# One mask instruction for two chunks, and both batches in one pass of the experts' first layer

## What was changed

One DVE instruction now masks two neighbouring chunks. It stands 1.5 beats behind the pair sums of the odd one, and PE's wait for it counts pairs of chunks. In the experts' first layer, the normalized tokens are transposed batch by batch, so that both batches lie side by side in the free dimension on the same 64 partitions. One matmul for each expert then works on 256 tokens instead of two matmuls on 128 each, and one activation reads 256 columns. The tiles `hid` hold experts 0 to 3 and 4 to 7 of both batches, instead of one batch each. The router's logits take two matmuls instead of one.

```diff
@@
-MASK_AT = 3
+MASK_AT = 1.5
@@
-    xn_t = sb("xn_t", [128, T])
+    xn_t = sb("xn_t", [C, 2 * T])
@@
-    hid = [prob[:, :, :, :].rearrange("t a b j -> t (a b) j"), prob_t[:, :, :, :].rearrange("t a b j -> t (a b) j")]
+    hid = [tile[:, :, :, :].rearrange("t a b j -> t (a b j)").rearrange("t (e n) -> t e n", e=E // 2)
+           for tile in (prob, prob_t)]
@@ -808,19 +809,23 @@
                 yield from prepare(pair, d)
 
         def mask(pair, c):
+
             dve.wait_ge(dense_e_ready, BEATS * pair.n + c + 1)
-            V.scalar_tensor_tensor(ew[:, c % EW_RING, 2 * T:4 * T], ew[:, c % EW_RING, 0:2 * T], CHOSEN,
-                                   ew[:, c % EW_RING, 2 * T:4 * T], ALU.is_gt, ALU.mult).then_inc(dense_w_ready, 1)
+            both = ew[:, (c - 1) % EW_RING:(c - 1) % EW_RING + 2, :]
+            V.scalar_tensor_tensor(both[:, :, 2 * T:4 * T], both[:, :, 0:2 * T], CHOSEN, both[:, :, 2 * T:4 * T],
+                                   ALU.is_gt, ALU.mult).then_inc(dense_w_ready, 1)
 
         def dense(pair):
-            for c in range(BEATS - MASK_AT):
-                yield c + MASK_AT
-                mask(pair, c)
+            for c in range(1, BEATS, 2):
+                if c + MASK_AT < BEATS:
+                    yield c + MASK_AT
+                    mask(pair, c)
 
         def tail(pair):
-            for c in range(BEATS - MASK_AT, BEATS):
-                yield c + MASK_AT - BEATS
-                mask(pair, c)
+            for c in range(1, BEATS, 2):
+                if c + MASK_AT >= BEATS:
+                    yield c + MASK_AT - BEATS
+                    mask(pair, c)
 
         def nothing(pair):
             return iter(())
@@ -1147,19 +1152,18 @@
             A.activation(b_rstd0[:, :], b_log[:, :], ACT.Exp, scale=-0.5).then_inc(b_root_ready, 1)
             yield BACK["xn_copy"]
             act.wait_ge(xn_tr, count)
-            A.copy(xn_t[:, :], px[:, 1, 0:128]).then_inc(xn_t_ready, 1)
+            A.copy(xn_t[:, :], px[0:C, 1, 0:2 * T]).then_inc(xn_t_ready, 1)
             yield BACK["gap_e"]
             act.wait_ge(gap_ready, count)
             A.activation(gap_e[:, :], gap[:, :], ACT.Exp).then_inc(gap_e_ready, 1)
             yield BACK["hid"]
-            for p in range(2):
-                for a in range(2):
-                    act.wait_ge(hid_mm, 4 * done + 2 * p + a + 1)
-                    for i in range(4):
-                        e = 4 * a + i
-                        last = A.activation(hid[p][:, e, :], px[:, a, HID * i:HID * i + HID], ACT.Gelu,
-                                            bias=b1_sb[:, e:e + 1])
-                    last.then_inc(hid_ready, 1)
+            for q in range(4):
+                act.wait_ge(hid_mm, 4 * done + q + 1)
+                for i in range(2):
+                    e = 2 * q + i
+                    last = A.activation(hid[e // 4][:, e % 4, :], px[:, q % 2, 2 * T * i:2 * T * i + 2 * T], ACT.Gelu,
+                                        bias=b1_sb[:, e:e + 1])
+                last.then_inc(hid_ready, 1)
             A.preload_act_table_set("natural_log_exp_and_others")
             yield BACK["store"]
             hold(act, out_ready, count)
@@ -1268,7 +1272,7 @@
         def product(pair, c):
             d, k = divmod(c, CHUNKS)
             u, i = divmod(c, QUAD)
-            hold(pe, dense_w_ready, BEATS * pair.n + c + 1)
+            hold(pe, dense_w_ready, BEATS // 2 * pair.n + c // 2 + 1)
             if i == 0:
                 hold(pe, tab_loaded[u % TAB_RING], 16 * (QUADS // TAB_RING) * pair.n + 16 * (u // TAB_RING) + 16)
             if k == 0 and positive(DENSE * pair.n + d):
@@ -1408,25 +1412,28 @@
             last.then_inc(z_mm, 1)
             yield BACK["xn_tr"]
             hold(pe, xn_ready, count)
-            TR(px[:, 1, 0:128], xn[:, :, :].rearrange("t p c -> t (p c)"), ident[:, :]).then_inc(xn_tr, 1)
+            for p in range(2):
+                last = TR(px[0:C, 1, T * p:T * p + T], xn[:, p, :], ident[:, :])
+            last.then_inc(xn_tr, 1)
             yield BACK["logit"]
             hold(pe, xn_t_ready, count)
-            M(px[:, 0, 0:2 * E], xn_t[:, :], wr_sb[:, :], start=True, stop=True).then_inc(logit_mm, 1)
+            for p in range(2):
+                last = M(px[:, 0, E * p:E * p + E], xn_t[:, T * p:T * p + T], wr_sb[0:C, 0:E], start=True, stop=True)
+            last.then_inc(logit_mm, 1)
             yield BACK["hid"]
             hold(pe, gap_ready, count)
-            for p in range(2):
-                for a in range(2):
-                    if p == 1:
-                        hold(pe, hid_ready, 4 * done + a + 1)
-                    for i in range(4):
-                        last = M(px[:, a, HID * i:HID * i + HID], w1_sb[lanes(p), 4 * a + i, :], xn_t[lanes(p), :],
-                                 start=True, stop=True)
-                    last.then_inc(hid_mm, 1)
+            for q in range(4):
+                if q >= 2:
+                    hold(pe, hid_ready, 4 * done + q - 1)
+                for i in range(2):
+                    last = M(px[:, q % 2, 2 * T * i:2 * T * i + 2 * T], w1_sb[0:C, 2 * q + i, :], xn_t[:, :],
+                             start=True, stop=True)
+                last.then_inc(hid_mm, 1)
             yield BACK["y"]
             hold(pe, hid_ready, 4 * count)
             for p in range(2):
                 for e in range(E):
-                    last = M(px[:, p, C * e:C * e + C], hid[p][:, e, :], w2_sb[:, e, :], start=True, stop=True)
+                    last = M(px[:, p, C * e:C * e + C], hid[e // 4][:, e % 4, T * p:T * p + T], w2_sb[:, e, :], start=True, stop=True)
             last.then_inc(y_mm, 1)
 
         def nothing(pair):
```

## The computation

```python
# product-key memory: 16 best sub-keys on either side, then the 16 best of their 256 sums
scores, idx = top_k(sim, 16)
score = scores[0][..., :, None] + scores[1][..., None, :]
final_scores, pk_idx = top_k(score.reshape(b, n, 8, 256), 16)
final_scores = softmax(final_scores)
k = einsum('bnhk,bnhkd->bnhd', final_scores, keys_table[ind])
v = einsum('bnhk,bnhkd->bnhd', final_scores, values_table[ind])
...
# experts
for e in range(8):
    h = gelu(einsum('bsd,dh->bsh', xn, W1[e]) + b1[e], approximate=False)
    y_e = einsum('bsh,hd->bsd', h, W2[e]) + b2[e]
    y = y + y_e * w_full[..., e, None]
```

## Baseline

| | |
|---|---|
| time, median of three runs | 21713.81 us (21707.2 to 21727.85) |
| the profiled execution's own time | 21716.98 us |
| span of the profile | 21715.2 us |
| mean granted TensorE clock | 0.758 |
| PE busy | 12875.3 us (59%), 67936 instructions |
| DVE busy | 10151.4 us (47%), 43072 instructions |
| ACT busy | 8712.9 us (40%), 23491 instructions |
| POOL busy | 8180.2 us (38%), 8223 instructions |

### Its profile

How to read it: one execution, slowest core, us unless ns; L and a number is a source line. 1 busy time by engine, 2 the same in 40 slices (tenths; PEclk the granted TensorE clock), 3 DMA queues, 4 the chain that set the end, 5 groups by cost and what they waited for, 6 DMA issues and landing times.

```text
span 21715.2 us, 277117 instructions
## 1 busy us (share of the span) xinstructions
PE 12875.3 (59%) x67936; PEld 9014.6 (42%) x67936; DVE 10151.4 (47%) x43072; ACT 8712.9 (40%) x23491; POOL 8180.2 (38%) x8223
## 2 busy tenths in 40 slices
PE   4555565556655665656555566656655565656556
PEld 3444444434444444434444444434444444434444
DVE  4445444444454544545444444444454444545443
ACT  2433444434444443334433444334444343434434
POOL 3333333343333334333333333343433334333332
PEclk7777777777777777777777777777777777777777
DMA  1111111111111111111111111111111111111111
GB/s 50 51 51 53 51 51 51 51 52 50 52 51 52 51 51 51 52 50 51 51 52 52 51 52 51 50 52 51 52 51 52 51 51 52 52 51 52 51 51 44
DMA packets 595742, 1109.74 MB, mean 51 GB/s; under 512 B 183249, under 2 KB 200145, under 8 KB 594001
## 3 DMA queue, kind: packets, MB, share of 16 engines
q0 software_dynamic: 262144, 537.40, 9.7%
q1 hardware_dynamic: 314192, 547.90, 8.7%
q10 hardware_dynamic: 17696, 4.46, 0.1%
HBM read 1084.90 MB, written 4.19 MB: 50 GB/s over the span
## 4 chain that ended last, share of the span: by engine, by line
PE 39%; issue 25%; another core or an unknown queue 15%; DVE 10%; ACT 9%; DVEq 2%; ACTq 0%; POOL 0%; POOLq 0%
PE p_d L1276 10%; PE p_g L1320 8%; PE p_s L1263 5%; ACT ew L1025 4%; PE p_f L1246 3%; PE p_s L1265 3%; ACT gath L1067 2%; DVE ew L812 2%; PE p_x L1429 2%; ACT prob L1112 1%; PE p_x L1369 1%; DVE top_i L665 1%; PE p_f L1232 1%; PE p_x L1422 1%
## 5 line engine op out<-in xcount | busy, mean ns | idle before, releaser
L554 POOL DMA_INDIRECT gath<-in_table,idx x8192 | 8163.3, 996 | 13365.9 <-PE p_g L1320 6803.0
L1025 ACT ACTIVATE ew<-p_s 128x512 f32<-128x512 f32 x8192 | 4790.5, 604 | 10625.6 <-remote 5963.7
L1276 PE MATMUL p_d<-ew,tab 128*128 128x256 f32 x16384 | 5500.5, 420 | 2128.2 <-ACT dense_t_sb L1030 1198.6
L812 DVE SCALAR_TENSOR_TENSOR ew<-ew 128x256 f32<-128x256 f32 x8192 | 3332.4, 422 | 7173.3 <-issue 3804.3
L1263 PE MATMUL p_s<-mov,pair_sel 128*128 128x512 f16 x8192 | 3427.3, 419 | 3380.3 <-issue 2559.3
L1276 PEld LDWEIGHTS p_d<-ew,tab 128*128 128x128 f32 x16384 | 2787.4, 212 | 3441.0 <-issue 2681.1
L1067 ACT ACTIVATE gath<-gath,kv_w 128x128 f32<-128x128 f32 x8192 | 2865.1, 408 | 0.0
L1263 PEld LDWEIGHTS p_s<-mov,pair_sel 128*128 128x128 f16 x8192 | 876.9, 107 | 4169.0 <-issue 3972.9
L1265 PE MATMUL p_s<-mov,pair_sel 128*128 128x256 f16 x8192 | 2420.2, 295 | 94.5 <-issue 92.1
L1320 PE MATMUL p_g<-gath,ident 128*128 128x256 f32 x8192 | 2046.0, 394 | 2.3 <-issue 2.2
L1320 PEld LDWEIGHTS p_g<-gath,ident 128*128 128x128 f32 x8192 | 1608.5, 199 | 285.2 <-issue 52.0
(11 more groups left out here) (230 smaller groups left out, 13707.2 us busy)
## 6 DMA issues: line engine op xcount, KB each, us to landing
tab<-in_dense_t SPq DMA_DIRECT2D x2048, 256.0 KB
gath<-in_table,idx POOLq DMA_INDIRECT x8192
xin<-in_x SPq DMA_DIRECT2D x64, 128.0 KB
out<-h_out ACTq DMA_DIRECT2D x64, 64.0 KB
row_consts<-in_rows SPq DMA_DIRECT2D x1, 548.0 KB, 4.4
w_sb<-in_w SPq DMA_DIRECT2D x1, 512.0 KB, 5.7
w_sb<-in_w ACTq DMA_DIRECT2D x1, 256.0 KB, 4.7
gath<-in_wqpk_t SPq DMA_DIRECT2D x1, 256.0 KB, 5.4
```

What stands on the lines that cost most here:

```text
L554: G.indirect_dma_start(out=gath[:, slot, k, :], out_offset=None, in_=table[:, :], in_offset=bass.IndirectOffsetOnAxis(ap=idx[pair.par][:, ...
L812: V.scalar_tensor_tensor(ew[:, c % EW_RING, 2 * T:4 * T], ew[:, c % EW_RING, 0:2 * T], CHOSEN, ew[:, c % EW_RING, 2 * T:4 * T], ALU.is_gt, ...
L1025: A.activation(ew[:, c % EW_RING, :], p_s[c % PS_RING][:, :], ACT.Exp).then_inc(dense_e_ready, 1)
L1276: last = M(p_d[:, 0:2 * T], tab[:, u % TAB_RING, i, :], ew[:, c % EW_RING, 2 * T:4 * T], start=(k == 0), stop=(k == CHUNKS - 1))
```

## On the chip

Run time stayed within half a per cent, up by 0.44%.

The kernel with the change takes 21809.32 us (median of 8 runs, 21769.48 to 21840.34), the kernel before 21715.68 us beside it (8 runs, 21680.39 to 21727.85). The ratio is 1.0044, with a 95% interval of 1.0033 to 1.0054. The change makes the kernel slower by 0.44%, which is 94 us or 1.5 us per pair of batches.

What follows compares the result with a forecast made beforehand. Between gather stretches DVE was taken to set the pace, with GpSimd waiting for its indices. Masks 5 us, experts 0 to 1, minus 1 to 2 for stalls: about 4 us per pair, 250 us; 21,460 us predicted, between 21,200 and 21,740.

Steps and rivals of the forecast that it cites:

- How a pair runs: Pair of 339 us: DVE work saved between gather stretches moves the next gathers forward; saved during gathers, it is worth nothing.
- DVE's saving: Mask instructions: two masks (844 ns) become one of about 690, saving 9.9 us per pair; about half counts, 5 us.
- The price of the nearer place: Odd chunk masked 1.5 beats behind instead of 3: DVE stands still sooner when ACT does, costing 1 to 2 us.
- The experts' part: Experts' first layer: eight activations of 256 columns replace sixteen of 128; ACT saves 2 to 3 us, 0 to 1 counted.
- the copy that the forecast took as a guide: Experts' first layer on ACT: a copy of 256 columns takes 371 ns, against 383 ns per activation of 128.
- The sum: All terms together: about 4 us saved per pair, 64 x 4 = 250 us over the run.
- strongest way to the other side: Selection: ACT's exponentials hold DVE; later index list costs 2 us more than shorter masks save; 21,840 us; slower 0.16.

## Afterwards

### Why the prediction was wrong

The forecast was 21,460 us and faster; the kernel takes 21,809 us and is 0.44% slower. The main cause is the place of the doubled mask. The change moved it from 3 to 1.5 beats behind the pair sums of the odd chunk (2.5 behind those of the even one). With the whole change kept and the mask put back at 3 beats (4 for the even chunk), the kernel takes 0.9698 of the time before, against 1.0044: 11.7 us of the 339 us of a pair.

For what follows: GpSimd issues a pair's 128 gathers in eight units of 16. It waits before the first unit for DVE's indices, and before the third, fifth and seventh for PE's sums, which free the slots.

- **How a pair runs: right in outline.** The forecast took the pair as stretches with gathers, in which work saved on DVE is worth nothing, and stretches between them, at whose end GpSimd waits for DVE's indices or PE's sums. From before to after, the wait for the indices grows by 2.0 us per pair, that before the fifth unit by 0.5 and the gathers themselves by 1.1, and the wait before the third unit shrinks by 1.9. But what the engines get done during the gathers does count: with each chunk's own mask at 1.5 beats, 13.7 chunks pass during the third and fourth unit in place of 7.0, and the next wait is 45.5 us in place of 52.9.
- **DVE's saving: the right size for one instruction, the wrong size for the kernel.** Two masks of 422 ns became one of 692, as estimated. The forecast counted half of the saving, 5 us per pair. By two kernels that differ only in merging, it is worth 2.3 us with the pair of chunks at 1.5 beats (two single masks 1.0150, one doubled 1.0082, times 339 us), and 8.9 us at 3 beats (0.9898 and 0.9636). In each case the two kernels ran on different chips and are compared by their ratios. In the change the masks take 497 us less over the run, and DVE's waits in front of them 1646 us more.
- **The price of the nearer place: the step that failed.** For the odd chunk's mask at 1.5 instead of 3 beats behind (the forecast says behind its product, but the distance is to its pair sums) it took off "one beat of lost work at a stall", 1 to 2 us per pair, from no row. Two single masks placed where the doubled one stands, with no other edit, cost 1.50%, 5.1 us per pair. DVE then meets ACT's exponential of the odd chunk before it is done, and it runs in order, so the selection behind the mask waits too. Inside the wait for the indices, the waits of the masks that ACT ended are 0.8 us per pair before, 3.9 in the change and 0.9 with its mask at 3 beats. The indices come 2.0 us later per pair than before, although DVE has less to do. The total of such waits is no measure of the loss: it goes from 2935 us to 6098 in the change, but it is 5795 with each chunk's own mask at 1.5 beats, and that kernel is 0.2% faster than before (0.9978). The selection accounts for about 2 of the 5.1 us; how the rest comes about was not isolated.
- **What was overlooked.** The forecast priced the indices alone. Most of the 11.7 us by which the place of the mask decides lies at the next wait of GpSimd, for the last head's sum, before its third unit: 12.9 us per pair before, 11.0 after, 2.8 with the mask at 3 beats. The experts' second layer stands in front of this sum in PE's stream and takes 29.9 us per pair before, 20.5 after and 6.2 with the mask at 3 beats. It works as a switch. With the doubled mask at 2.25 beats, 33 of 57 pairs have a layer of 8.0 us or more and wait about 10 us, and 24 have a layer of 7.6 us or less and wait 4 us or less. With the mask at 1.5 beats all pairs wait, 9.6 us or more.
- **The experts' part: right in sign, small in size.** 0 to 1 us was counted, and alone it saves 0.62%, 2.1 us. The activations of 256 columns take 471 to 476 ns, more than the 371 ns of the copy that the forecast took as a guide: eight of them save 2.2 us of ACT's time against sixteen of about 375 ns, which is within the 2 to 3 us that it named for ACT (its own rows give 3.2). Which of its parts gives the 2.1 us was not tested.
- **The sum.** With the measured terms it would have been -2.1 (experts) + 5.1 (place) - 2.3 (merging) = +0.7 us per pair, and +1.5 was measured. The forecast's own strongest way to the other side, DVE held by ACT inside the selection so that the indices come later, 2 us per pair and 21,840 us, had a chance of 0.16. Its mechanism and its 2 us are what the trace shows; that its total also comes near 21,809 is partly luck, since the gathers' 1.1 us and the 1.9 us at the third unit nearly cancel.

Two things stay open. One is why more chunks pass during the third and fourth unit of gathers when each chunk's own mask stands at 1.5 beats than when two masks stand in one place. The other is what slows PE during the gathers. The granted TensorE clock was not varied by itself either: its mean is 0.758 before, 0.763 after and 0.771 with the mask at 3 beats. It is higher in the slower of the first two, so it does not explain the loss, but it may be a part of the gain at 3 beats.

### What to carry to other kernels

When an in-order engine consumes another's results, the distance of its instruction behind the producer is a parameter of its own: an edit that merges instructions and shortens that distance at once should be timed with the old distance too, for here one number turned +0.4% into -3.0%. A cheaper instruction is worth its saving only where its engine does not wait for its operands; put the instruction's time beside the idle time before it, and count only the stretch whose end another engine waits for. In a kernel with one serial engine, write down each of its waits per round before pricing a change, since a saving can show up at the next wait and not at the one it was meant for. And look at the waits round by round, for a mean of 7.1 us was here a mixture of 10 us and of 4 us or less.

### What the runs showed of the hardware

While GpSimd issues indirect DMAs back to back, one per 1.28 us on average (164.2 us for 128), the other engines slow down, and the profile names no releaser ("issue"): PE starts 1.7 weight loads per us against 4.5 outside in the trace of before, and matmuls of the experts' second layer come one or a few at a time, with idle times of 0.4 to 2.3 us between them. That the gathers are the cause is inferred from the coincidence; no run is without them. The slowdown begins with a delay. Averaged over forty pairs in steps of 2 us, PE's weight loads stay at one per us or below from 22 us after the first gather of a pair on in the kernels before and after, and from 36 us on with the doubled mask alone at 3 beats, which lets the whole second layer (it begins some 18 us after that gather) pass in 5 us. After the first gather of the fifth unit they are below one from 4 us on in all three, and come back for a few us some 15 to 20 us after it. The Trainium skill, "Runtime: NRT & Kernel Launch", section "Instruction fetch mechanics", says that each engine's sequencer fetches its instructions through a DMA queue of its own; a fetch that is held up by the gathers would be one candidate. No run here shows it, and the trace of before speaks rather against it: packets of 16 KB on an instruction queue take 1.09 us (median) during gathers and 1.02 us outside, and from 10,184 to 10,231 us, where PE falters in the second layer and behind it, no instruction packet starts at all.

The kernels with the doubled mask at 3 beats are also less regular. The distance from one pair's first exponential to the next is 331 to 345 us for nearly all pairs after, and 285 to 369 us with the mask at 3 beats, at a shorter mean (338 and 326 us).
